# The loads of the next pair's stacked operands are issued by ACT in place of SP

### What does this kernel compute?

```python
# x, ctx: (16, 128, 128) f32; 16 heads of 8; 8 experts, hidden size 512
qh = heads(layernorm(x) @ Wq.T + bq)
kh, vh = heads(ctx @ Wk.T + bk), heads(ctx @ Wv.T + bv)
attn = softmax(einsum('bhqd,bhkd->bhqk', qh, kh) / sqrt(8))
x = x + merge(einsum('bhqk,bhkd->bhqd', attn, vh)) @ Wo.T + bo
n = layernorm(x)
top1 = argmax(softmax(n @ router_w + router_b))
for i in range(8):
    a, g = split(n @ w1[i] + b1[i])
    out += where(top1 == i, (a * sigmoid(g)) @ w2[i] + b2[i], 0)
result = x + out
```

### What was edited?

The function that issues the two loads of a pair's stacked operands now takes the engine as an argument. The first two pairs' loads stay with SP. Those of the six later pairs are issued by ACT, at the start of the slot with u = 0 and ahead of its first exponential, with the same two waits, and so go through ACT's DMA queue.

```diff
+        def load_qk(eng, pair, c):
+            for h in range(2):
+                src = qk_dram[bass.ds(pair, 1), :, :, h, :, :].rearrange("o q k i t -> k (o q) (i t)")
+                dst = qk[c][64 * h:64 * h + ROWS, :, :, :].rearrange("k q i t -> k q (i t)")
+                eng.dma_start(dst, src).then_inc(qk_in, 16)
 ...
         @block.sync
-            def load_qk(pair, c):
-                (the same, with sp.dma_start)
 ...
-            load_qk(0, 0)
+            load_qk(sp, 0, 0)
 ...
-            load_qk(1, 1)
+            load_qk(sp, 1, 1)
 ...
             def slot_fn(b, p, u, c, now, nxt, prev, prev2, route):
-                if now and u == 0 and not (isinstance(p, int) and p in (0, PAIRS - 1)):
-                    sp.wait_ge(qk_in, 32 * (p + 1))
-                    wait(sp, b_mm, 2 * b)
-                    load_qk(p + 1, 1 - c)
                 if now and u == 1:
                     load_expert(p)
 ...
         @block.scalar
             def slot_fn(b, p, u, c, now, nxt, prev, prev2, route):
 ...
+                if now and u == 0 and not (isinstance(p, int) and p in (0, PAIRS - 1)):
+                    act.wait_ge(qk_in, 32 * (p + 1))
+                    wait(act, b_mm, 2 * b)
+                    load_qk(act, p + 1, 1 - c)
                 if now:
                     exps(0)
```

### What did one profiled run look like?

The page is one execution under the profiler, slowest core; times in us unless marked ns, Lnnn a source line. Parts: engine busy times, 40 slices in busy tenths (PEclk is TensorE's granted clock), DMA queues, the critical chain, the costliest instruction groups (busy, mean ns, idle before and its releaser), DMA issues.

```text
span 300.4 us, 6458 instructions
## 1 busy us (share of the span) xinstructions
PE 206.8 (69%) x1769; PEld 141.0 (47%) x1769; DVE 184.9 (62%) x595; ACT 117.6 (39%) x258; POOL 128.0 (43%) x372
## 2 busy tenths in 40 slices
PE   0096622075878868798786788730299999999981
PEld 0085521053545545565454555420137667667661
DVE  7949998046666786765567655335056757667650
ACT  2057640053543544344335434230034534445440
POOL 1454340001013564646455465665224455465542
PEclk9997985559865756655557555555579999999997
DMA  6597799406456564644655420801321222212000
GB/s 181 184 316 204 163 328 296 113 2 211 75 178 108 176 135 119 162 92 158 123 176 126 129 99 4 278 2 36 106 55 34 57 70 64 70 51 59 24 5 0
DMA packets 32539, 35.79 MB, mean 119 GB/s; under 512 B 2931, under 2 KB 27380, under 8 KB 32512
## 3 DMA queue, kind: packets, MB, share of 16 engines
q1 hardware_dynamic: 30192, 30.92, 38.2%
q0 software_dynamic: 1504, 3.17, 3.7%
q10 hardware_dynamic: 816, 1.39, 1.6%
HBM read 22.77 MB, written 12.95 MB: 119 GB/s over the span
## 4 chain that ended last, share of the span: by engine, by line
PE 39%; DVE 16%; DMA 14%; issue 12%; DVEq 6%; POOL 5%; SPq 3%; ACT 3%; POOLq 1%; ACTq 0%
PE scores L944 8%; DMA qk<-qk_stacked 7%; PE bank L963 7%; PE scoresT L944 6%; PE bank L842 4%; DMA qk<-maxT 3%; PE bank L969 3%; DVE rowmax L660 3%; DVEq L723 3%; PE scores L821 2%; SPq L371 2%; DMA qk_stacked<-b_sb 2%; PE bank L906 2%; PE bank L909 2%; PE scoresT L831 1%
## 5 line engine op out<-in xcount | busy, mean ns | idle before, releaser
L660 DVE TENSOR_REDUCE rowmax<-scores 128x8 f32<-128x1024 f32 x32 | 39.0, 1219 | 25.5 <-PE scores L821 25.5
L550 ACT ACTIVATE probsT<-scoresT 128x1024 f32<-128x1024 f32 x32 | 32.7, 1023 | 25.2 <-PE scoresT L831 23.7
L510 POOL DMA_INDIRECT out<-final,numbers x23 | 22.6, 984 | 37.8 <-DVE final L781 36.1
L842 PE MATMUL bank<-probsT,vpad 128*32 128x128 f32 x512 | 31.6, 390 | 1.9 <-ACT probsT L550 1.8
L556 ACT COPY maxT<-bank 24x128 bf16<-24x128 bf16 x32 | 8.2, 255 | 58.3 <-PE bank L870 58.3
L468 POOL TENSOR_TENSOR var<-mv,eps 128x1 f32<-128x1 f32 x16 | 3.1, 192 | 62.8 <-DVE mv L690 62.8
L831 PE MATMUL scoresT<-qk 51*128 51x128 bf16 x256 | 18.4, 289 | 14.3 <-DMA qk<-maxT 14.2
L963 PEld LDWEIGHTS bank<-w_sb,ctx_all 128*128 128x128 f32 x184 | 22.4, 192 | 8.3 <-issue 8.3
L963 PE MATMUL bank<-w_sb,ctx_all 128*128 x184 | 24.5, 276 | 1.6 <-ACT ctx_all L605 1.6
L944 PE MATMUL scores<-w_sb,gotT 128*128 x48 | 24.6, 637 | 0.8 <-POOL experts L490 0.8
L821 PE MATMUL scores<-qk 48*128 48x128 bf16 x256 | 17.9, 284 | 7.7 <-DVE rowmax L660 5.7
(11 more groups left out here) (178 smaller groups left out, 487.3 us busy)
## 6 DMA issues: line engine op xcount, KB each, us to landing
qk<-qk_stacked SPq DMA_DIRECT2D x16, 384.0 KB, 6.3
b_sb<-b SPq DMA_DIRECT2D x9, 512.0 KB, 5.7
w_sb<-w SPq DMA_DIRECT2D x8, 512.0 KB, 3.5
qk_stacked<-w_sb SPq DMA_DIRECT2D x4, 768.0 KB, 7.3
qk_stacked<-b_sb SPq DMA_DIRECT2D x4, 768.0 KB, 6.8
tile_rows<-empty SPq DMA_DIRECT2D x1, 2967.0 KB, 12.1
got<-tile_rows SPq DMA_DIRECT2D x23, 129.0 KB, 2.0
w_sb<-w SPq DMA_DIRECT2D x8, 256.0 KB, 3.8
```

Of the source, the lines that this page charges most:

```text
L510: g.indirect_dma_start(out, bass.IndirectOffsetOnAxis(numbers[k][:, :], 0), final[k][:, :], None, bounds_check=TOKENS - 1, oob_is_err=Fals ...
L550: a.activation(probsT[g][:, :, :, :].rearrange("k h j q -> k (h j q)"), scoresT[:, :, :].rearrange("k h q -> k (h q)"), ACT.Exp, scale=flo ...
L660: v.tensor_reduce(rowmax[w][:, :].rearrange("t (h i) -> t h i", h=2)[:, :, QUAD * g:QUAD * (g + 1)], scores[:, :, :].rearrange("t h (j k) ...
L842: last = t.matmul(bank[4][32 * j:32 * j + 32, f * S:(f + 1) * S], vpad[u][:, 4 * f + j, :], probsT[g][:, h, j, :], start=True, stop=True)
```

### What were the times without the change?

| | |
|---|---|
| median of 3 runs | 303.36 us (301.51 to 307.68) |
| the profiled execution: its time, its span | 302.59 us, 300.4 us |
| PE busy | 206.8 us, 69% |
| weight loads (PEld) busy | 141.0 us, 47% |
| DVE busy | 184.9 us, 62% |
| ACT busy | 117.6 us, 39% |
| POOL busy | 128.0 us, 43% |
| mean granted TensorE clock | 0.732 of full speed |
| the stacked operands' loads | 16 issues, 384 KB each, 6.3 us to landing |

### What happened to the run time?

Change in run time: +3.6%.

The changed kernel took 312.68 us (median, 309.9 to 315.42) beside 301.58 us for the kernel before on the same chip: a ratio of 1.0358, 95% interval 1.030 to 1.0415, so 3.6% slower. Times here are medians of all executions, while ratios leave out those more than 1.5% above the fastest of the same kernel, so a ratio is not quite the quotient of two medians. The forecast was 303.0 us, 298.5 to 307.5. The profiled execution took 314.23 us with a span of 312.4 us; the granted clock is 0.726 of full speed, before 0.732.

The account below looks back on a forecast made before the run. The prediction took TensorE to pace the attention slots, fed by a chain over DVE, ACT and SP, with neither ACT nor the DMA engines full. It summed 303.4 - 1.4 + 1.0 = 303.0 us, within 298.5 to 307.5.

Parts of the forecast that it names:

- the small loads of maxima no longer queue behind the big one: Attention slots: small loads freed from queueing behind the big load; TensorE needs both only next slot; no size given.
- ACT can start it about 1 us sooner: Slot at 123 us: ACT's last copy done at 122.68, SP began the load's issue at 123.73.
- The gain of at most 2.7 us: Attention slots, 60 to 200 us: TensorE's idle time for the loads, 1.8 + 0.9 us; half, 1.4 us, taken.
- The cost of ACT's issues, 1.0 us: Ahead of ACT's first exponential: two issues, 0.89 us; some 0.3 us showing in six slots, 1.8 us, partly taken up.
- The strongest way to slower: ACT's issues take twice 0.89 us, delaying the exponential in six slots: 7 us, 310.4 us; over 2% slower 0.10.

### Why was the prediction wrong?

The kernel became 3.6% slower, 312.68 us against 301.58, because ACT starts the 768 KB load of the next pair's operands about when SP issues the second group's row maxima for the present batch (each batch's maxima come in two groups of eight heads, each group in two transfers of 3 KB). These 3 KB transfers, needed at once, took 4.8 to 7.0 us instead of passing ahead of the load (one with nothing large around it took 1.79 us in the kernel before), and TensorE waited for them in each of the six slots with a load: 1.81 + 3.56 + 2.48 + 1.33 + 0.88 + 3.34 = 13.4 us. With ACT still issuing, but behind those maxima and behind its exponential, the kernel took 303.44 us, a ratio of 0.997. With SP issuing everything it took 318.73 us, a ratio of 1.052, with the load just ahead of those maxima, and 306.06 us, a ratio of 1.013, with the load 1.7 to 3.0 us ahead of them.

Point by point:

- *The step that failed* was the sentence that the small loads of maxima no longer queue behind the big one, and that TensorE needs them only in the next slot. It looked at the maxima issued after the load, those of the next batch. It missed those issued just ahead of it on the same queue, the second group's of the present batch, which TensorE reads in the same slot. On SP's queue program order put them first. The move to ACT took away that order, and the 0.74 us between SP's two issues was enough for the load to get in. The trace of the kernel before had the warning: in the slot at 123 us, from which the forecast took its microsecond, ACT's last copy ended at 122.68 us and SP was issuing small loads until 123.37 us.
- *"ACT can start it about 1 us sooner"* was right in direction and too small: the load was issued 0.16 us after ACT's copy of the maxima, where SP had taken 1.83 us in the corresponding slot, so 1.7 us sooner. ACT's sequencer did not wait for its copies to end. The forecast booked the earlier start as a gain alone; it was what did the harm.
- *The gain of at most 2.7 us*, TensorE's idle time for the load, was sized well. Those waits are gone after the change, and with the load cut to an eighth of its bytes the kernel was 0.6% faster with SP issuing and 0.9% with ACT, 1.8 to 2.7 us of 303.
- *The cost of ACT's issues, 1.0 us*, is not seen: with all these loads cut to an eighth of their bytes the kernel took 299.55 us with ACT issuing and 299.87 with SP.
- *The strongest way to slower* was put at 310.4 us, near the measured time, by another mechanism: ACT's issues taking twice 0.89 us and delaying the exponential. They took 0.80 us in the slot at 91.68 us and at most 1.11 us, beside 0.89 us for SP, and at an eighth of the bytes the same issues at the same place cost nothing.
- *The account closes roughly.* In the slots' stretch TensorE's matmuls waited for the operands and the maxima for 1.8 + 3.9 = 5.7 us before, and for the maxima alone for 25.9 - 10.4 = 15.5 us after, with the wait at the first slot's start left out. The difference of 9.8 us is most of the 12.0 us by which the profiled stretch grew, of which 10.8 us were idle time of TensorE. The rest was not taken apart.

The Trainium skill says on "DMA: Bandwidth & Descriptors", in "Issuing engines are not separate DMA queues", that DMAs of different issuing engines run on the same 16 DMA engines and interleave, and that a second issuing engine saves only issue time. The trace agrees on the sharing: the load took 98.9% of the DMA engines' time from 93 to 97 us, and 15 packets of SP's queue went between its 187. Here that interleaving did not keep the small transfer short.

Left open: why so few of the small packets went between the load's. The runs show that a load ahead on the same queue does harm of the same size, not what share a second queue would get under other packet sizes.

### What carries over to other kernels?

Before a large transfer is moved to another engine's queue, list the small transfers that used to be issued just ahead of it and who waits for them: program order on one sequencer gave them their lead, and the move gives it up. If the big transfer has slack and the small one none, keep the big one's issue behind the small ones', with a semaphore between the engines; here that wait, with the load moved behind the exponential, brought back all of the 3.6%. An earlier start of a transfer is a gain only when nothing urgent shares the DMA engines with it.

### What was not expected of the hardware?

- A 3 KB transfer issued beside 768 KB from another engine's queue took up to 7.0 us to land, where the load's two halves took 5.9 us (median); issued 1.6 and 0.9 us ahead of the load, the 30 packets of two such transfers had all moved 2.6 us after the first issue.
- ACT's queue issued its DMA at 91.68 us, as its 0.57 us copy at 91.68 began and ahead of the 0.40 us copy at 92.16 that stands before it in the program. So ACT's DMA issue did not wait for the compute instructions ahead of it, and a start estimated from the end of ACT's last copy came out too late.
